# A decoder layer on one core: order of the late cross slots, and who compares the ternary weights and when

### Which function is being tuned?

```python
# cross-attention, per sequence b (8 heads of 64)
qh = softmax(q, axis=-2) * SCALE;  kh = softmax(k, axis=-1)
out = einsum('bhde,bhdn->bhen', einsum('bhdn,bhen->bhde', kh, vh), qh)
out = Wo @ out + bo
x = layernorm(x + out / max(norm(out), 1e-12) * g * sqrt(64))

# feed-forward, 512 -> 2048 -> 512
def bitlinear(x, w, scale):
    thr = mean(abs(w)) * 0.7
    return x @ (sign(w) * (abs(w) > thr) * scale).T
x = layernorm(x + bitlinear(silu(bitlinear(x, gate_w, gate_scale)) * bitlinear(x, up_w, up_scale), down_w, down_scale))
```

### What was edited?

- Slot 65 runs ahead of the turns of the first half, slots 66 and 67 after the turns 1 and 2, and slot 68 + n after unit n; before, slots 65 to 68 followed the four turns one by one, and slot 69 + n followed unit n.
- The turns of the second half follow units 10, 12, 13 and 14 instead of 9, 11, 13 and 14.
- From chunk 16 on, GpSimd compares only the even chunks, two units ahead of the unit in which VectorE quantises them. VectorE compares the odd ones itself, directly ahead of quantising them, and counts them in a semaphore of their own.
- The loads of `wv` and `wo` count in the semaphore of the scale tables, and both users wait for all five loads.

```diff
+def by_dve(q):
+
+    return q >= EARLY and q % 2 == 1
+
 def compare(nc, eng, on, keep, q):
...
     on.tensor_scalar(keep["below"][:, q % BELOW, :], keep["raw"][:, q % RAW, :],
-                     keep["thr"][:, 3 + matrix:4 + matrix], None, ALU.is_lt).then_inc(keep["below_done"], 1)
+                     keep["thr"][:, 3 + matrix:4 + matrix], None, ALU.is_lt).then_inc(keep["below_done" if not by_dve(q) else "dve_below_done"], 1)
 
 def quantise(nc, dve, keep, q):
...
-    dve.wait_ge(keep["below_done"], q + 1)
+    if by_dve(q):
+        dve.wait_ge(keep["dve_below_done"], (q - EARLY) // 2 + 1)
+    else:
+        dve.wait_ge(keep["below_done"], q + 1 if q < EARLY else EARLY + (q - EARLY) // 2 + 1)
...
-    SLOTS_IN_TURNS = 1 + KT
-    turn_after = {9: 0, 11: 1, 13: 2, 14: 3}
+    AHEAD = 2
+    SLOTS_IN_TURNS = KT
+    turn_after = {10: 0, 12: 1, 13: 2, 14: 3}
...
-                    pe.wait_ge(m["fold_in"], 32)
+                    pe.wait_ge(m["tables_in"], 80)
...
             schedule(pe, slot)
+            late_slot(slot, ALL + 1)
             for k in range(KT):
                 turn(0, k)
-                late_slot(slot, ALL + 1 + k)
+                if k in (1, 2):
+                    late_slot(slot, ALL + 1 + k)
...
             schedule(dve, slot)
+            late_slot(slot, ALL + 1)
             for k in range(KT):
                 split_low(k)
-                late_slot(slot, ALL + 1 + k)
+                if k in (1, 2):
+                    late_slot(slot, ALL + 1 + k)
             for n in range(NB * HT):
                 for q in range(made_by(n), made_by(n + 1)):
+                    if by_dve(q):
+                        compare(nc, dve, nc.vector, keep, q)
                     quantise(nc, dve, keep, q)
...
             schedule(pool, slot)
-            for k in range(KT):
+            for k in range(KT - 1):
                 late_slot(slot, ALL + 1 + k)
+            for q in range(EARLY, made_by(AHEAD)):
+                if not by_dve(q):
+                    compare(nc, pool, nc.gpsimd, keep, q)
             for n in range(NB * HT):
-                for q in range(made_by(n), made_by(n + 1)):
-                    compare(nc, pool, nc.gpsimd, keep, q)
+                for q in range(made_by(n + AHEAD), made_by(n + 1 + AHEAD)):
+                    if not by_dve(q):
+                        compare(nc, pool, nc.gpsimd, keep, q)
                 late_slot(slot, ALL + SLOTS_IN_TURNS + n)
```

More of the change, by code:

```diff
@@ L962, in cross_ffn_block @@
                  "rn_done", "attended", "residual", "chain", "rstd_done", "y_done", "half8_set", "c_scaled",
-                 "rn_raw", "tables_in", "s_done", "s_across", "fold_in", "folded", "u_done")
+                 "rn_raw", "tables_in", "s_done", "s_across", "folded", "u_done")
         m = {name: sem("x_" + name) for name in names}
@@ L1227, in ffn_scales @@
                 if step == 0:
-                    dve.wait_ge(m["tables_in"], 48)
+                    dve.wait_ge(m["tables_in"], 80)
                     nc.vector.tensor_tensor(both[:], gate_s[:], up_s[:], ALU.mult).then_inc(m["s_done"], 1)
@@ L1443, in slot @@
                     split(i + 1, 0)
-            act.dma_start(wv, ins["wv"]).then_inc(m["fold_in"], 16)
-            act.dma_start(wo, ins["wo"]).then_inc(m["fold_in"], 16)
+            act.dma_start(wv, ins["wv"]).then_inc(m["tables_in"], 16)
+            act.dma_start(wo, ins["wo"]).then_inc(m["tables_in"], 16)
             scale_context(0)
@@ L1564, in decoder_layer @@
         keep["below_done"] = whole.enter_context(nc.semaphore("below_done"))
+        keep["dve_below_done"] = whole.enter_context(nc.semaphore("dve_below_done"))
         keep["x1_stored"] = whole.enter_context(nc.semaphore("x1_stored"))
```

### What did one profiled run look like?

The page is one execution under the profiler, slowest core; times in us unless marked ns, Lnnn a source line. Parts: engine busy times, 40 slices in busy tenths (PEclk is TensorE's granted clock), DMA queues, the critical chain, the costliest instruction groups (busy, mean ns, idle before and its releaser), DMA issues. The chain is left out here.

```text
span 1021.4 us, 24336 instructions
## 1 busy us (share of the span) xinstructions
PE 932.0 (91%) x9038; PEld 611.9 (60%) x9038; DVE 771.4 (76%) x1499; ACT 628.7 (62%) x1598; POOL 494.9 (48%) x416
## 2 busy tenths in 40 slices
PE   0459999999999999999999599999999989899997
PEld 0447767777777777777777255555555554344443
DVE  5689989999767777877676289899999946675344
ACT  2367878878766666666666278888888843334200
POOL 1468868878623222322223155667666744880000
PEclk9879999999999999999999879999999999899999
DMA  9645565652212223313201132121111111330011
GB/s 324 238 150 164 159 184 151 180 161 87 72 43 84 84 88 103 104 32 107 62 12 33 37 134 59 31 64 62 43 58 42 45 34 53 93 93 0 1 42 42
DMA packets 46803, 90.74 MB, mean 89 GB/s; under 512 B 6048, under 2 KB 12064, under 8 KB 46688
## 3 DMA queue, kind: packets, MB, share of 16 engines
q1 hardware_dynamic: 45008, 87.76, 27.3%
q10 hardware_dynamic: 1680, 1.44, 0.4%
HBM read 84.82 MB, written 4.36 MB: 87 GB/s over the span
## 5 line engine op out<-in xcount | busy, mean ns | idle before, releaser
L462 PE MATMUL pj<-keep_xt_hi,keep_weights 128*128 128x128 f16 x2560 | 233.4, 222 | 28.9 <-PEq L68 11.3
L462 PEld LDWEIGHTS pj<-keep_xt_hi,keep_weights 128*128 128x128 f16 x2560 | 197.2, 99 | 49.5 <-issue 41.2
L462 PE MATMUL pj<-keep_xt_lo,keep_weights 128*128 128x128 f16 x1280 | 225.2, 222 | 0.0
L815 POOL TENSOR_TENSOR rot<-by_cos,by_sin 128x640 f32<-128x640 f32 x64 | 108.4, 1693 | 235.6 <-DVE by_sin L569 235.6
L532 PE MATMUL oacc<-keep_weights,c_hi 128*128 128x512 f16 x512 | 153.6, 382 | 2.5 <-DVE c_lo L678 2.5
L742 ACT ACTIVATE by_sin<-pj 64x256 f32<-64x256 f32 (+1 forms) x256 | 110.4, 431 | 41.2 <-PE pj L462 36.3
L462 PEld LDWEIGHTS pj<-keep_xt_lo,keep_weights 128*128 128x128 f16 x1280 | 126.8, 99 | 0.0
L767 ACT ACTIVATE probs<-probs,neg_max 128x64 f32<-128x64 f32 x256 | 85.9, 336 | 24.1 <-DVE neg_max L658 18.5
L532 PE MATMUL oacc<-keep_weights,c_lo 128*128 128x512 f16 x256 | 97.8, 382 | 0.0
L1498 POOL TENSOR_TENSOR queries_keys<-queries_keys,q_rcp 128x512 f32<-128x512 f32 x64 | 66.7, 1042 | 58.7 <-DVE q_rcp L1257 56.9
L854 POOL TENSOR_SCALAR keep_below<-keep_raw,keep_thr 128x512 bf16<-128x512 f32 x48 | 80.4, 1683 | 9.3 <-DVE keep_ternary L862 6.9
(11 more groups left out here) (241 smaller groups left out, 2394.9 us busy)
## 6 DMA issues: line engine op xcount, KB each, us to landing
keep_weights<-in_w_int SPq DMA_DIRECT2D x28, 640.0 KB, 5.4
keep_raw<-in_ffn_w SPq DMA_DIRECT2D x48, 256.0 KB, 3.0
keep_ffn_in<-scale_scratch SPq DMA_DIRECT2D x30, 256.0 KB, 3.8
keep_ffn_in<-in_ffn_w SPq DMA_DIRECT2D x24, 256.0 KB, 3.8
keep_wqk_lo<-scale_scratch SPq DMA_DIRECT2D x15, 256.0 KB, 4.2
keep_x_out<-scale_scratch SPq DMA_DIRECT2D x14, 256.0 KB, 3.2
keep_wqk_hi<-in_ffn_w SPq DMA_DIRECT2D x12, 256.0 KB, 3.4
keep_wqk_lo<-in_ffn_w SPq DMA_DIRECT2D x12, 256.0 KB, 3.8
```

Source lines behind the costliest of these rows:

```text
L462: last = nc.tensor.matmul(pj[:, out:out + HD], w[:, g, k, at:at + HD], xs[:, k * P:(k + 1) * P], start=(k == 0 and part == 0), stop=(k == ...
L815: nc.gpsimd.tensor_tensor(rot[:].rearrange("p (b h q) -> p h b q", b=2, h=GH + 1), by_cos[:].rearrange("p (h b q) -> p h b q", h=GH + 1, b=2),
```

### How long did it take before?

| | before |
|---|---|
| median of 3 runs | 1022.81 us (1018.23 to 1024.37) |
| profiled execution | 1023.25 us, span 1021.4 us |
| TensorE busy | 932.0 us (91%) |
| VectorE busy | 771.4 us (76%) |
| ScalarE busy | 628.7 us (62%) |
| GpSimd busy | 494.9 us (48%) |
| compares on GpSimd | 48, 80.4 us, 1683 ns each |

### What was predicted before the run?

The prediction took TensorE to bound the kernel where the change acts; 1.5 us (opening) + 5.5 us (gap) - 0.5 us (new waiting) = 6.5 us saved, giving 1016.3 us, range 1011.5 to 1022.

### Faster or slower?

The edit hardly moved the run time (-0.38%).

| | before | after |
|---|---|---|
| median of 20 runs | 1022.62 us | 1018.22 us |
| ratio | | 0.9962, 95% interval 0.9952 to 0.9972 |
| profiled execution | 1023.25 us, span 1021.4 us | 1019.78 us, span 1017.8 us |
| TensorE busy | 932.0 us | 930.5 us |
| VectorE busy | 771.4 us | 779.5 us |

A forecast was written before the change was run, and what follows sets the result against it.

The forecast's parts named there:

- The gap: First turn of the second half: TensorE's 3.29 us idle and 2.5 us of slow matmuls nearly vanish, saving about 5.5 us.
- The opening: Start of the feed-forward part: with cross slot 65 ahead and last attend behind unit 0, TensorE's turns finish about 1.5 us earlier.
- VectorE's compares: Sixteen compares of about 0.6 us on VectorE, mostly inside the lead of two buffers, cost 0.5 us of new waiting.
- strongest rival: VectorE's longer rounds hold up units 11 to 15 and the last tile, keeping the clock drop: 1024 us; no separate chance.
- the dense stretch: From 879.00 us TensorE works without a gap to the last tile, so earlier savings should reach the end whole.

The follow-up runs named there:

- the compares alone: Kernel before with only compares changed: GpSimd two units ahead, odd chunks from 16 on VectorE, loads of wv and wo counted with the tables; 1017.53 us, ratio 0.9973.

### Why was the prediction right in its range and wrong in two of its terms?

The forecast was 1016.3 us, 6.5 us less than before, with 1011.5 to 1022 as range. The measured median is 1018.22 us, 3.9 us less by the ratio, so the direction and the range held and the saving was 60% of the forecast. The range ended only 0.6 us below the time before, so to lie inside it says little; the terms say more.

**The main cause.** The kernel got faster because GpSimd now compares the weights two units ahead. Before, the compare for unit 8 was issued behind GpSimd's root of the last tile (the inverse square root of its layer norm), and GpSimd stood idle for 5.40 us for that root's input with the compare still to do. Timeline of the kernel before:

```profile
872.73 0.58 POOL L1524 TENSOR_TENSOR rstd<-veps,keep_neg_half 128x1 f32<-128x1 f32 x1 [5.40 <-DVE veps L1319]
873.29 1.57 POOL L854 TENSOR_SCALAR keep_below<-keep_raw,keep_thr 128x512 bf16<-128x512 f32 x1
```

VectorE stood 2.25 us for the compare, so the last normalised tile came late, TensorE was idle for 3.29 us, and it then worked at half clock (granted clock 0.50). Comparing two units ahead, with nothing else of the change but the counting of two loads, took the time from 1021.16 to 1016.01 us (ratio 0.9946, interval 0.9926 to 0.9965). In the traces that saved 6.46 us and the whole change 4.60; the timed intervals overlap. Moving half of the later compares to VectorE without the lead gave 0.9996, with the 2.25 us still there. Moving the turns alone gave 0.9990.

**The gap, forecast at 5.5 us: right in size, at 6.1 us.** Idle time and slow matmuls did go together, as forecast. But the forecast credited the lead, VectorE's share and the later turn as one bundle. The runs show that the lead suffices: with the turn still after unit 9, the compares alone closed the gap (tile done at 873.62, turn at 873.72). In the whole change the new slot order makes the tile one unit later and the new turn asks for it one unit later, so the two cancel; with and without the turns moved, the kernel with the changed compares and the old slot order saved the same 4.48 us.

**The opening, forecast at 1.5 us: this step failed.** It said that running cross slot 65 ahead of the turns, and the last attend behind unit 0, would let the turns finish 1.5 us earlier. The last turn came 9.82 us after the last cross transposes but two, before 9.95 us, and unit 3 started 0.16 us later by the same measure. At the same clock two traces with the new slot order took 25.41 and 25.46 us to unit 3, four with the old one 25.21 to 25.31. The forecast had looked at GpSimd's 3.49 us of waiting. That wait did shrink, to 2.34 us, but it wasn't what the turns waited for: the last cross transpose waited 1.27 us for a copy by ScalarE in both kernels, and in both that copy stands behind the high split of the second turn, which itself waits for TensorE. The attend's 3.65 us were only moved to the other side of unit 0, and TensorE has to do them all the same.

**VectorE's compares, forecast at 0.5 us of new waiting: mis-sized, 1.5 us.** The forecast gave VectorE every other compare and feared, as its strongest rival, that this would delay the last tile as well; it didn't, as the tile was done at 880.19 and the turn started at 880.25. Each compare cost 0.52 us of a round (4.49 us against 3.97), near the estimate of 0.6. The forecast then let nearly all of it vanish in the lead of the two buffers. In fact the buffers' lead did cover units 11 to 15, but TensorE met the lag at another point: unit 16 needs the last low split, which VectorE makes behind its whole backlog. TensorE waited 1.35 us there, and the stretch from unit 11 to the last output tile but one grew from 122.38 to 123.91 us. With all compares back on GpSimd, still two units ahead, the wait was gone, that stretch took 122.38 us again, and the time was 1015.13 us (ratio 0.9944). The timed intervals of that kernel (0.9926 to 0.9962) and of the change (0.9952 to 0.9972) overlap, so the 1.5 us rest on the traces.

**What the forecast left out.** It took a saving ahead of the dense stretch to reach the end whole. That held where VectorE had no backlog: with the compares two units ahead and all of them on GpSimd, the stretch from unit 11 on took the same 122.38 us as before. But TensorE's gap was also the time in which VectorE caught up. With the turns moved and nothing else, TensorE reached unit 11 6.4 us earlier, then waited 2.54 us at unit 16, worked at half clock behind that (0.50 from 906 to 908 us), and kept 1.65 us.

The terms as measured: 0.2 us lost in the opening, 6.1 gained at the gap, 1.5 lost at unit 16, together 4.4 us in the profiled executions.

### What carries over to other kernels?

Where an engine serves two chains in one instruction stream, look at what stands ahead of the late step: a cheap helper operation issued behind a step that waits for another chain delays everything that needs it, and issuing it two units ahead cost nothing here, not even a buffer more. Before a gap of the busiest engine is filled by reordering, count who uses that gap to catch up; here VectorE had been hidden behind it, and filling it by order alone kept 1.65 us of 6.4 in the trace and no gain that the timed runs can tell from none. Don't relieve an engine that keeps up by loading one that doesn't: GpSimd's 1.94 us a compare was enough here, and VectorE's 0.52 us was not to spare.

### What did the runs show of the hardware?

- The same compare (128x512, f32 to bf16) has a median of 1566 ns on GpSimd and of 480 ns on VectorE in the profile after, a factor of 3.3. VectorE's ternary step over the same elements with two tensors as inputs has 749 ns. The Trainium skill, in "VectorE: DVE Perf Modes", section "Mode 2×_2P", says that an operation with one tensor input in SBUF can use both read ports for it, and one with two can't; the two VectorE durations, 480 and 749 ns, fit that. In "GPSIMD Engine Reference", section 4.1, it says of elementwise work on GpSimd that "1-input is roughly line-rate"; the factor measured here says otherwise for this compare, and the measurement stands. GpSimd's multiply of two inputs over 128x512 f32 has a mean of 1042 ns in the same profile, less than the compare of one.
- VectorE's ternary step took 1.17 us where it ran beside a compare on GpSimd (in the kernels with only the turns moved and with every other compare on VectorE but none ahead) and 0.74 us alone, and GpSimd's compares took 1.94 us each in a run of 13 against 1.56 us alone. The Trainium skill, in "GPSIMD Engine Reference", section 8, says that GpSimd shares its SBUF interfaces with VectorE, with contention where a VectorE instruction is in a 2-port mode or has two SBUF inputs; the ternary step has two, but no run changed the sharing by itself, so this cause is argued and not shown.
- TensorE's granted clock fell to 0.50 behind idle times of 3.29, 2.56 and 2.54 us in three traces, and stayed at 1.00 behind 1.35, 1.79 and 1.81 us in three others. In the opening, where TensorE waits several times for 0.2 to 1.3 us, it stayed at 1.00 in one trace, was 0.50 for 3 to 4 us in six, and for 10 us in one. The opening took 24.33 us in the first of these and 27.46 us in the last, a spread as large as most terms of the sum.
